# Row sums as one scaling per tile on GpSimd, and ScalarE's normalised rows on half the columns

## What was changed

GpSimd no longer adds the normalised rows. It multiplies each tile's rows by a gain, 1 + 1/std, and adds the shift, -mean/std, in one step per tile. ScalarE makes the gain from 1/std in a new step on 4 columns, and writes the normalised rows on the first 128 columns only. The last unit, whose rows VectorE normalises, keeps the addition, on four tiles in place of two halves. Since GpSimd now reads gain and shift, VectorE waits for the previous unit's row sums before it writes them again. GpSimd's loop over the units is unrolled.

```diff
         shift = sb("shift", [P, 4, UT])
+        gain = shift[:, 0]
...
             def add_rows(k):
 
                 pool.wait_ge(ln_rows[3], k + 1)
-                for b in range(UB):
-                    ins = pool.tensor_tensor(half(x_all, k, b), half(x_all, k, b), half(xn_all, k, b), ALU.add)
+                for i in range(UT):
+                    if isinstance(k, int) and k == UNITS - 1:
+                        ins = pool.tensor_tensor(x_all[:, UT * k + i, :], x_all[:, UT * k + i, :], xn_all[:, UT * k + i, :], ALU.add)
+                    else:
+                        ins = pool.tensor_scalar(x_all[:, UT * k + i, :], x_all[:, UT * k + i, :], gain[:, i:i + 1],
+                                                 shift[:, 3, i:i + 1], ALU.mult, ALU.add)
                 ins.then_inc(base_ready, 1)
...
-            phase_b(1)
-            with pool.Fori(2, UNITS - AHEAD) as k:
+            for k in range(1, UNITS - AHEAD):
                 phase_b(k)
...
                 act.wait_ge(ln_shift[n], k + 1)
                 stand_alone(act, "act")
+                some = slice(0, P if n == 3 else D)
+                if n == 3:
+                    act.activation(gain, rstd[:, n], ACT.Identity, bias=ones[:, 0:1])
                 for i in range(UT):
-                    ins = act.activation(xn_all[:, UT * k + i, :], x_all[:, UT * k + i, :], ACT.Identity,
+                    ins = act.activation(xn_all[:, UT * k + i, some], x_all[:, UT * k + i, some], ACT.Identity,
                                          scale=rstd[:, n, i:i + 1], bias=shift[:, n, i:i + 1])
                 ins.then_inc(ln_rows[n], 1)
...
             def scale_and_shift(n, k):
                 dve.wait_ge(ln_std[n], k + 1)
                 if after(k, 1):
-                    dve.wait_ge(ln_rows[n], k)
+                    dve.wait_ge(base_ready if n == 3 else ln_rows[n], k)
```

## What the kernel has to compute

```python
def _layernorm(x, axis=-1, eps=1e-05):
    m = jnp.mean(x, axis=axis, keepdims=True)
    v = jnp.var(x, axis=axis, keepdims=True)
    return (x - m) / jnp.sqrt(v + eps)

x = x + _L0_gnn_ref(_layernorm(x), adj, L0_gnn_weight, L0_gnn_bias)   # adj @ x @ weight + bias
x = x + _L0_ffn_ref(_layernorm(x), L0_ffn_weight)                     # x and weight rounded to fp8, matmul
x = x + _L1_gnn_ref(_layernorm(x), adj, L1_gnn_Wq, L1_gnn_Wk, L1_gnn_Wv)
# q, k, v; rel = adj.T * (q @ k.T); rel / norm of its rows; rel @ v
x = x + _L1_ffn_ref(_layernorm(x), L1_ffn_W, L1_ffn_b)
# reads columns 0, 1, 29, 64..79, 80..95, 96..111, 112..127 of its input,
# and returns that input with up to 2 added in two places of columns 128..159
```

## Baseline

| | value |
|---|---|
| median of 3 | 448.01 us (447.75 to 449.27) |
| profiled execution: time / span | 447.25 us / 445.4 us |
| TensorE | 411.2 us busy, 92% of the span |
| VectorE | 376.3 us, 84% |
| ScalarE | 326.0 us, 73% |
| GpSimd | 266.9 us, 60% |
| chain that ended last | PE 73%, DVE 11%, ACT 5%, issue 4%, POOL 3%, DMA 2% |
| attention stage | from about 175 us to 387 us |

### Its profile

How to read it: one execution, slowest core, us unless ns; L and a number is a source line. 1 busy time by engine, 2 the same in 40 slices (tenths; PEclk the granted TensorE clock), 3 DMA queues, 4 the chain that set the end, 5 groups by cost and what they waited for, 6 DMA issues and landing times.

```text
span 445.4 us, 9501 instructions
## 1 busy us (share of the span) xinstructions
PE 411.2 (92%) x2729; PEld 362.2 (81%) x2729; DVE 376.3 (84%) x1079; ACT 326.0 (73%) x811; POOL 266.9 (60%) x276
## 2 busy tenths in 40 slices
PE   7999999999969779999999999999999999668991
PEld 7788888888858669998989999999999999665550
DVE  4898889897897888999999999999999887995751
ACT  2399788888743658888878898889888887545850
POOL 3543243342603667898889999999998536613405
PEclk9999999999988999999999999999999999969996
DMA  7968000000000000100110111011001111011000
GB/s 241 332 200 251 25 0 0 0 1 0 0 1 1 2 1 1 47 16 32 47 47 0 47 47 38 9 47 47 26 21 47 47 47 49 1 49 47 10 0 13
DMA packets 19509, 20.46 MB, mean 46 GB/s; under 512 B 872, under 2 KB 19360, under 8 KB 19360
## 3 DMA queue, kind: packets, MB, share of 16 engines
q1 hardware_dynamic: 18416, 19.38, 13.3%
q10 hardware_dynamic: 688, 0.66, 0.5%
q0 software_dynamic: 384, 0.19, 0.3%
HBM read 11.74 MB, written 8.49 MB: 45 GB/s over the span
## 4 chain that ended last, share of the span: by engine, by line
PE 73%; DVE 11%; ACT 5%; issue 4%; POOL 3%; DMA 2%; SPq 0%; ACTq 0%; DVEq 0%; POOLq 0%
PE psum L933 12%; PE psum L945 11%; PE psum L1038 9%; PE psum L1072 9%; PE psum L1048 8%; PE psum L1059 6%; PE psum L1020 3%; PE psum L1001 3%; PE psum L1082 2%; PE psum L1167 2%; DMA x_all<-in_x 2%; DVE x_all L1569 2%; PE psum L995 2%; PE psum L916 2%; ACT xn_all L608 1%
## 5 line engine op out<-in xcount | busy, mean ns | idle before, releaser
L441 POOL TENSOR_TENSOR x_all<-x_all,q_rows 128x1024 f32 (+1 forms) x16 | 37.8, 2360 | 64.8 <-DVE buf_w L1321 30.5
L516 POOL TENSOR_TENSOR rel_low<-buf_r,rel_high 128x256 fp32r<-128x256 f32 x64 | 58.3, 932 | 30.1 <-ACT rel_high L737 29.1
L619 ACT ACTIVATE xn_all<-x_all,shift,rstd (+1 forms) x116 | 60.1, 593 | 9.5 <-DVE shift L1356 9.5
L608 ACT ACTIVATE xn_all<-x_all,nmean (+1 forms) x120 | 59.6, 498 | 6.0 <-ACT nmean L716 2.8
L502 POOL TENSOR_TENSOR x_all<-x_all,xn_all (+1 forms) x32 | 44.2, 1401 | 16.3 <-DVE xn_all L1951 12.8
L1297 DVE BATCH_NORM_STATS2 stats<-x_all 128x6 f32 (+1 forms) x124 | 43.3, 410 | 2.2 <-DMA x_all<-in_x 1.9
L494 POOL TENSOR_TENSOR q_rows<-buf_t,buf_m 128x512 bf16<-128x512 f32 x30 | 40.0, 1355 | 8.3 <-DVE buf_t L1532 8.3
L709 ACT ACTIVATE buf_n<-x_all,shift,rstd 128x256 f32 (+1 forms) x60 | 32.7, 594 | 0.0
L729 ACT CAST qk_t_high<-psum 128x512 fp32r<-128x512 f32 x32 | 18.5, 577 | 18.9 <-PE psum L1038 18.9
L485 POOL TENSOR_SCALAR buf_m<-buf_m 128x512 f32<-128x512 f32 x30 | 17.9, 614 | 22.0 <-DVE buf_m L1367 22.0
L933 PE MATMUL psum<-adj_t,buf_n 128*128 128x256 f32 x128 | 29.1, 380 | 0.6 <-DVE buf_n L1342 0.6
(11 more groups left out here) (237 smaller groups left out, 1257.0 us busy)
## 6 DMA issues: line engine op xcount, KB each, us to landing
out<-x_all SPq DMA_DIRECT2D x16, 512.0 KB, 2.9
x_all<-in_x SPq DMA_DIRECT2D x15, 512.0 KB, 4.4
mlp_sb<-in_mlp SPq DMA_DIRECT2D x1, 1255.5 KB, 8.9
x_all<-in_x SPq DMA_DIRECT2D x2, 256.0 KB, 3.5
adj_t<-in_adj_turned ACTq DMA_DIRECT2D x1, 256.0 KB, 3.5
gnn_w_sb<-in_gnn_w ACTq DMA_DIRECT2D x1, 256.0 KB, 4.4
ffn_w_sb<-in_ffn_w SPq DMA_DIRECT2D x1, 256.0 KB, 8.3
q_t<-in_wv_turned SPq DMA_DIRECT2D x1, 256.0 KB, 8.4
```

The costliest lines, as they stand in the source:

```text
L516: ins = pool.tensor_tensor(rel_t[1][:, b, m], rel_32[:, b, m], rel_t[0][:, b, m].bitcast(F32), ALU.subtract)
L608: ins = act.activation(xn_all[:, UT * k + i, :], x_all[:, UT * k + i, :], ACT.Square, bias=nmean[:, i:i + 1], accum_out=squares[:, i:i + 1])
L619: ins = act.activation(xn_all[:, UT * k + i, :], x_all[:, UT * k + i, :], ACT.Identity, scale=rstd[:, n, i:i + 1], bias=shift[:, n, i:i + 1])
```

## Forecast, written ahead of the run

The prediction took TensorE to bound the attention stage; GpSimd's and ScalarE's savings become waits, so zero on the path, with perhaps 0.2 us from GpSimd's later steps: 447.8 us, range 446.4 to 449.2.

## Timing with the edit

Change in run time: -0.85%.

| | before | after |
|---|---|---|
| median | 448.42 us (447.75 to 449.72) | 444.77 us (444.10 to 445.83) |
| ratio | | 0.9915, 95% interval 0.9896 to 0.9934 |
| profiled execution: time / span | 447.25 / 445.4 us | 445.42 / 443.7 us |
| TensorE busy | 411.2 us | 412.8 us |
| GpSimd / ScalarE busy | 266.9 / 326.0 us | 264.5 / 322.4 us |

A forecast was written before the change was run, and what follows sets the result against it.

The forecast's parts named there:

- TensorE bounds the attention stage: Attention stage, 240 to 260 us: TensorE sets the pace, busy 20.00 us, against GpSimd's 19.15 and ScalarE's 16.95.
- the work saved on ScalarE and GpSimd only lengthens their waits: Attention units: both savings become longer waits; GpSimd already waited 0.78 us for ScalarE, and ScalarE 0.97 us for TensorE.
- the sum on the path is zero: Attention stage: savings on GpSimd and ScalarE take nothing off the path; perhaps 0.2 us from GpSimd reaching later steps sooner.
- saving of 0.4 to 0.9 us a unit: GpSimd's row sums: two additions, 3.07 us together, become four scalings of 0.55 us, 2.2 us.
- A unit of the attention stage was put at 13.2 us: Attention stage: a unit takes about 13.2 us, with twelve units in the loop or near it.
- The feared loss: GpSimd's scalings at 0.9 us, 3.6 against 3.07, delay later steps 0.2 us in twelve units: about 450.5 us; slower 0.17.
- VectorE's new wait for the row sums of the previous unit: VectorE's shift waits for the previous sums: harmless, as sums ended at 245.8 us and the shift began at 248.5.

## Review

### Why the kernel became faster, and why the prediction missed it

The prediction was 447.8 us (446.4 to 449.2), that is, no change; the kernel went from 448.42 to 444.77 us. The main cause: the change cut GpSimd's row sums from two steps of 1.26 us into four of 0.56 us. VectorE's exponent step (on 1024 columns, it comes up 1.2 us after the sums start) and a step of these sums exclude each other: in the traces, whichever came second waited for the first. Before, it came up within a few hundredths of a microsecond of the boundary between the two additions, and in some units it went first, in others the second addition did. Where the second addition went first, the exponent step was held up: it took 1.8 us instead of 0.69, and the unit took 15.57 us instead of 14.98, with TensorE idle for 0.55 us, waiting for ScalarE's rows. The profiled execution of the kernel before had four such units among the eleven of the loop; the changed kernel had none, with the exponent step at 0.69 to 1.00 us. TensorE can bear a delay of that size: its wait was 0.55 us behind a step of 1.85 us and 0.40 us behind one of 1.70 us, so the wait begins at a step of about 1.3 us (an estimate from these two). The kernel before with nothing changed but four additions for two took 444.18 us against 448.12 (ratio 0.9927, interval 0.9898 to 0.9956), as much as the whole change gained (0.9915, interval 0.9896 to 0.9934). With one addition for two, which is less work for GpSimd still, it took 450.39 us, and TensorE waited in all eleven units.

Point by point:

- That TensorE bounds the attention stage was right, and so was the reading that the work saved on ScalarE and GpSimd only lengthens their waits. In a unit of the loop the row sums fell from 3.07 to 2.61 us and GpSimd's wait behind them grew from 0.78 to 1.19 us. With ScalarE's part alone (the gain step, and rows on half the columns) the kernel took 448.23 us against 448.12, ratio 1.0004 (0.9983 to 1.0024). With GpSimd's loop unrolled and nothing else the ratio was 1.0036 (1.0002 to 1.0069), no gain.
- The step that failed is "the sum on the path is zero", that is, that shorter row sums on GpSimd take nothing off what TensorE waits for. It was read from one stretch of 20 us (240 to 260 us), in which TensorE happened to be busy for 20.00 us. The two stretches ahead of it had 18.92 and 19.45 us, and that from 320 to 340 us had 19.45. The missing 2.2 us were four waits of TensorE for ScalarE's rows, which the table of waits listed. Followed back, they led to a VectorE step of 1.85 us whose like took 0.69 us a few units on. The prediction priced the row sums by how long they took, and not by what they kept from starting. (Its saving of 0.4 to 0.9 us a unit for them should by its own rows have read 0.3 to 0.9.)
- The size of the gain could not be had from that one trace. It had four long units, worth 2.3 us. The kernel before spread from 446.18 to 450.43 us over 20 executions, the version with four additions only from 443.90 to 445.51. If the 448.12 - 444.18 = 3.94 us of the medians are long units of 0.57 us, a usual execution of the kernel before had about seven of eleven (an estimate; the traces of the three kernels with two additions show four, six and six). 448.95, 448.38 and 447.25 us with six, six and four long units less 0.57 us each leave 445.5, 445.0 and 445.0 us, which is near the 444.77 us of the changed kernel.
- A unit of the attention stage was put at 13.2 us; it takes 15.0 us, and the loop has eleven such units. The error did not touch the forecast of the gain, which was zero, but it was a misreading of the timeline.
- The feared loss, scalings of 0.9 us each while VectorE is busy, didn't come. Their median was 0.560 us, as without company (0.554 us); in a unit of the loop one of the four was stretched, to at most 1.09 us, where the exponent step went ahead of it. Four of them took 2.6 us, not 3.6. Even at 3.6 us, the loss of 0.2 us a unit that the prediction put on them doesn't follow from its rows, where GpSimd's wait of 0.78 us behind the sums would have taken up all of the 0.5 us.
- VectorE's new wait for the row sums of the previous unit cost nothing that shows: the sums ended at 288.1 us and the shift began at 291.2.

The Trainium skill, "SBUF — State Buffer", section "Who interferes with whom", gives a reason why the two exclude each other: GpSimd works through VectorE's second pair of ports, and a VectorE step in a two-port mode and a GpSimd step take the pair for a whole instruction, the first to start blocking the other. That the exponent step runs in such a mode is not shown by any run here, but what follows from it is: the exponent step ended 0.55 us after the second addition where that went first (1.85 us against 0.69), and where it went first the pair of additions took 3.08 us against 2.52. By that rule the length of a GpSimd step bounds what VectorE can lose to it, and what VectorE loses is the part that is left of it. The traces agree: against 0.69 us the exponent step lost at most 0.15 us to additions of 0.72 us, 0.31 us to scalings of 0.56 us, 1.17 us to the second of two additions of 1.26 us, and 1.01 us to one of 2.38 us that had been under way for 1.23 us.

What stays open: nothing here shows what decides, in a given unit, which of the two engines goes first when they come up that close to each other. The part behind the units was 1.1 us longer in the profiled execution of the changed kernel, and nearly all of it is one wait of VectorE for TensorE, 2.30 us against 1.23: TensorE's granted clock was back at full, from 0.50, about 2 us later. Whether the change brings that about isn't shown: that part took 61.0 us here and 61.3 us with ScalarE's part alone, and 59.9 to 60.2 us in the four other kernels, but each has only one trace.

### What to carry to other kernels

When VectorE and GpSimd run side by side, look for one and the same VectorE step with two durations in one trace, and for the GpSimd step that lies under the longer one; cut that GpSimd step into shorter ones, even if their sum is longer, as it was here. Price a step on a side engine by what it can hold up and not by its busy time alone. Before calling an engine saturated, read every stretch of the stage and the table of waits: a wait that comes in some units and not in others can be a race that a small change wins or loses, and a wide spread of times (446.18 to 450.43 us here, 443.90 to 445.51 without the race) can be its sign.

### What the runs showed of the hardware

- A GpSimd addition of f32 took 0.72 us on 256 columns, 1.26 on 512 and 2.34 to 2.41 on 1024: 0.14 to 0.18 us of it is paid per step (an estimate: 2 x 1.26 - 2.38 and 2 x 0.72 - 1.26). Cutting the sums in four cost GpSimd 0.2 us a unit (3.27 us against 3.07 where the exponent step had gone first) and won 3.9 us in the kernel.
- A step that multiplies and adds two values per row took 0.56 us on 256 columns, less than the addition of two tensors on as many (0.72).
- ScalarE's step with scale and bias lost little with half its columns: four on 128 columns took 1.65 us against 2.07 to 2.08 on 256, and the gain step in front of them, on 4 columns, started 0.19 us ahead of them.
- A GpSimd step can hold up even a tiny VectorE step: one on 4 columns took 1.83 us behind an addition of 2.40 us and 0.71 us behind one of 1.3 us; both times it ended within 0.02 us of the addition.
